# First layer's attention: layer and sequence loops written out, semaphore waits against constants, two buffers for the projection weights

## What was changed

Both Python loops replace the run-time loops: the program now holds 6 x 8 = 48 copies of the list of steps on each of the five engines, with `it`, `b` and `l` known when the program is built, so every wait is against a constant and every address is fixed. `wqkv` and `scales` get two buffers, chosen by the layer's parity. Layers 0 and 1 are loaded at the start, and layer l + 2 after layer l's last projections; the load behind the last layer is dropped. The table for the next layer is still computed at the same step. The full diff:

```diff
--- before.py
+++ after.py
@@ -508,14 +508,14 @@
     with ExitStack() as ctx:
         r = Room(nc, ctx, name)
 
-        wqkv = r.sb("wqkv", [P, 3 * inner])
+        wqkv = r.sb("wqkv", [P, 2, 3 * inner])
         wo = r.sb("wo", [P, pairs, C])
         w1 = r.sb("w1", [P, 2 * hid])
         w2 = r.sb("w2", [P, nhc, C])
         b1 = r.sb("b1", [P, 2, nhc])
         b2 = r.sb("b2", [P, C])
         ln = r.sb("ln", [P, 2])
-        scales = r.sb("scales", [P, 2 * DH])
+        scales = r.sb("scales", [P, 2, 2 * DH])
         rope = r.sb("rope", [P, 4, TT, DH])
         table = r.sb("table", [P, 4, TT, DH])
         mask = r.sb("mask", [P, 2, GP * KEYS], BF16)
@@ -646,10 +646,9 @@
                 if not main:
                     body(e, 0, -1 if STEPS is BEFORE else BATCH, None, True)
                     return
-                with e.Fori(0, depth) as l:
-                    with e.Fori(0, BATCH - 1) as b:
-                        body(e, l * BATCH + b, b, l, False)
-                    body(e, l * BATCH + BATCH - 1, BATCH - 1, l, True)
+                for l in range(depth):
+                    for b in range(BATCH):
+                        body(e, l * BATCH + b, b, l, b == BATCH - 1)
 
             block = r.block()
 
@@ -657,20 +656,21 @@
             def _(e):
                 r.give_credit(e)
 
-                def load_qkv(one, *sem):
-                    e.dma_start(wqkv[:], w["wqkv"][one].rearrange("o c n -> c (o n)")).then_inc(qkv_ready, 16)
-                    e.dma_start(scales[:], w["scales"][one].broadcast_to([P, 2 * DH])).then_inc(qkv_ready, 16)
+                def load_qkv(l):
+                    e.dma_start(wqkv[:, l % 2], w["wqkv"][l]).then_inc(qkv_ready, 16)
+                    e.dma_start(scales[:, l % 2], w["scales"][l:l + 1].broadcast_to([P, 2 * DH])).then_inc(qkv_ready, 16)
                 if STEPS is BEFORE:
                     e.dma_start(rope[:], w["rope"]).then_inc(loaded, 16)
                     e.dma_start(mask[:], w["mask"]).then_inc(loaded, 16)
 
 
                     e.dma_start(ln[:], w["ln"][0:1].rearrange("o p a -> p (o a)")).then_inc(loaded, 16)
-                    load_qkv(slice(0, 1))
+                    load_qkv(0)
                     e.wait_ge(loaded, 48)
                 if not main:
                     return
                 flat = lambda t: t.rearrange("o p a b -> p (o a) b")
+                load_qkv(1)
 
                 def mix(it, tt):
 
@@ -698,8 +698,8 @@
                     for tt in range(TT):
                         mix(it, tt)
 
-                with e.Fori(0, depth) as l:
-                    one = bass.ds(l, 1)
+                for l in range(depth):
+                    one = slice(l, l + 1)
                     first, last = l * BATCH, l * BATCH + BATCH - 1
 
                     mix(first, 0)
@@ -718,13 +718,14 @@
                     e.dma_start(b2[:], w["b2"][one].broadcast_to([P, C])).then_inc(feed_ready, 16)
                     e.dma_start(ln[:], w["ln"][one].rearrange("o p a -> p (o a)")).then_inc(feed_ready, 16)
 
-                    with e.Fori(1, BATCH - 1) as b:
+                    for b in range(1, BATCH - 1):
                         mix_all(first + b)
                     mix_all(last)
-                    for done in ring.all_written(last, [s for s in uses if s[0] == "proj" and s[1] == TT - 1]):
-                        e.wait_ge(*done)
-                        e.sem_inc(passed, 1)
-                    load_qkv(bass.ds((l + 1) % depth, 1))
+                    if l < depth - 1:
+                        for done in ring.all_written(last, [s for s in uses if s[0] == "proj" and s[1] == TT - 1]):
+                            e.wait_ge(*done)
+                            e.sem_inc(passed, 1)
+                        load_qkv((l + 2) % depth)
 
             @block.gpsimd
             def _(e):
@@ -888,7 +889,7 @@
                             e.wait_ge(*cosed(it, (TT - 1,) + QK_ORDER[-1]))
                             for qk in range(2):
                                 f = QK_SCALE if qk == 0 else 1.0
-                                sc = scales[:, qk * DH:(qk + 1) * DH]
+                                sc = scales[:, 0 if l is None else (l + 1) % 2, qk * DH:(qk + 1) * DH]
                                 h2 = DH // 2
                                 e.scalar_tensor_tensor(table[:, 2 * qk], rope[:, 2 * qk], f, spread(sc, 1, TT),
                                                        ALU.mult, ALU.mult)
@@ -1013,7 +1014,8 @@
                                 e.sem_inc(passed, 1)
                             col = "qkv".index(what) * inner + 512 * c
                             e.wait_ge(*ring.read(it, ("shift",), ago(step, ("shift",))))
-                            e.matmul(bank[:], hT[:, tt * P:tt * P + P], wqkv[:, col:col + 512],
+                            layer = 0 if l is None else l + (1 if last and lag(step) < 0 else 0)
+                            e.matmul(bank[:], hT[:, tt * P:tt * P + P], wqkv[:, layer % 2, col:col + 512],
                                      start=True, stop=True).then_inc(full, 1)
                         elif kind == "turn":
                             _, tt, what, c = step
```

## What the kernel has to compute

```python
def attn_layer(x, Wqkv, qs, ksc, Wo):
    qkv = x @ Wqkv                       # 128 -> 3 * 1024
    q, k, v = (sh(t) for t in jnp.split(qkv, 3, -1))
    q = l2norm(q) * qs
    k = l2norm(k) * ksc
    q = q * cos * scale + rotate_half(q) * sin * scale
    k = k * cos * inv + rotate_half(k) * sin * inv
    out = local_attention(q, k, v)       # windows of 32, masked softmax over 64 keys
    return out.transpose(0, 2, 1, 3).reshape(b, n, INNER) @ Wo

# six layers, each on the token-shifted x:
#   x = x + attn_layer(shift(x));  x = x + ffn_layer(shift(x))
...
g = _silu(_L0_ffn_ref(xn, L0_ffn_Wqkv, L0_ffn_q_scale, ...))
x = x + s * g
```

## Where the time went without the edit

| quantity | value |
|---|---|
| time, median of 3 runs | 8935.75 us (8927.04 to 8942.2) |
| profiled execution | 8940.23 us, its span 8938.4 us |
| instructions in the span | 251590 |
| busy over the whole span | PE 6992.4 us (78%), PEld 55%, DVE 63%, ACT 56%, POOL 47% |
| mean granted TensorE clock | 0.888 |
| projection matmuls of this network (line 1016) start | from 666.0 to 5129.5 us, 593 ns median, 1222 ns longest |
| instruction queues (q8 and q14) | 13.04 MB and 1.34 MB |
| wqkv loads (line 661) | 7 of 1536 KB, 6.0 us median to landing |

### One profiled run, no edit

The page is one execution under the profiler, slowest core; times in us unless marked ns, Lnnn a source line. Parts: engine busy times, 40 slices in busy tenths (PEclk is TensorE's granted clock), DMA queues, the critical chain, the costliest instruction groups (busy, mean ns, idle before and its releaser), DMA issues. The chain is left out here.

```text
span 8938.4 us, 251590 instructions
## 1 busy us (share of the span) xinstructions
PE 6992.4 (78%) x92628; PEld 4914.0 (55%) x92628; DVE 5659.0 (63%) x11929; ACT 4985.7 (56%) x10706; POOL 4195.4 (47%) x3732
## 2 busy tenths in 40 slices
PE   5767998988888898898889859997888847743357
PEld 2325665666666666666666648886555523222245
DVE  6886666666666666566666636665666658854332
ACT  4446776767676677676667634443666745412112
POOL 4555555555555555555555514444444435531000
PEclk8888999999999999899999979998999978866578
DMA  3221111111111111111111120000000022232001
GB/s 128 118 91 37 36 36 46 36 36 43 39 35 42 40 36 36 45 36 33 46 37 36 38 67 6 5 5 16 16 19 16 18 108 117 117 109 72 20 0 28
DMA packets 234031, 412.59 MB, mean 46 GB/s; under 512 B 41944, under 2 KB 125360, under 8 KB 214128
## 3 DMA queue, kind: packets, MB, share of 16 engines
q1 hardware_dynamic: 225344, 377.76, 13.4%
q10 hardware_dynamic: 1584, 15.21, 0.4%
q0 software_dynamic: 6144, 5.25, 0.4%
HBM read 208.61 MB, written 32.18 MB: 27 GB/s over the span
## 5 line engine op out<-in xcount | busy, mean ns | idle before, releaser
L1016 PE MATMUL L0f_ring<-L0f_wqkv,L0f_hT 128*128 128x512 f32 x2324 | 1214.9, 630 | 119.3 <-DMA L0f_scales<-L_ffn_scales_dram 81.3
L762 POOL TENSOR_TENSOR L0f_qr<-L0f_qs,L0f_table 128x512 f32<-128x512 f32 x776 | 988.0, 1273 | 425.7 <-ACT L0f_qs L803 304.5
L769 POOL TENSOR_TENSOR L0f_qr<-L0f_qr,L0f_m 128x512 f32<-128x512 f32 x776 | 985.0, 1269 | 293.9 <-issue 150.8
L833 ACT ACTIVATE L0f_scores<-L0f_scores,L0f_nmx,L0f_rn 128x64 f32<-128x64 f32 x3072 | 980.4, 396 | 38.2 <-DVE L0f_nmx L938 37.6
L1073 PEld LDWEIGHTS L0f_o<-L0f_pT,L0f_vmix 64*64 64x64 f32 x18480 | 812.4, 144 | 147.3 <-issue 127.8
L1073 PE MATMUL L0f_o<-L0f_pT,L0f_vmix 64*64 64x32 f32 x18480 | 853.9, 228 | 36.0 <-ACT L0f_pT L841 24.7
L1073 PE MATMUL L0f_o<-L0f_pT,L0f_vb 64*64 64x32 f32 x6160 | 794.8, 227 | 0.0
L776 POOL TENSOR_TENSOR L0f_qr<-L0f_qr,L0f_rn 128x512 f32<-128x512 f32 x388 | 396.4, 1042 | 667.8 <-DVE L0f_rn L930 666.1
L849 ACT ACTIVATE L0f_oT<-L0f_o 128x512 f32<-128x512 f32 x385 | 238.2, 619 | 749.9 <-PE L0f_o L1073 749.9
L907 DVE TENSOR_TENSOR L0f_m<-L0f_ring,L0f_table 128x512 f32<-128x512 f32 x776 | 523.2, 686 | 206.3 <-ACT L0f_qs L803 201.3
L1073 PEld LDWEIGHTS L0f_o<-L0f_pT,L0f_vb 64*64 64x64 f32 x6160 | 642.4, 145 | 0.0
(11 more groups left out here) (538 smaller groups left out, 17293.8 us busy)
## 6 DMA issues: line engine op xcount, KB each, us to landing
L0f_vmix<-L0f_vb SPq DMA_DIRECT2D x768, 128.0 KB, 2.3
L0a_bc_all<-L0a_bc_rows SPq DMA_DIRECT2D x32, 2048.0 KB, 11.4
L2a_bc_all<-L2a_bc_rows SPq DMA_DIRECT2D x32, 2048.0 KB, 11.5
L0f_vmix<-L0f_vb SPq DMA_DIRECT2D x672, 64.0 KB, 2.0
L1f_vmix<-L1f_vb SPq DMA_DIRECT2D x96, 128.0 KB, 2.3
L0f_wqkv<-L_ffn_wqkv_dram SPq DMA_DIRECT2D x7, 1536.0 KB, 6.0
L2f_parts<-L2f_zero ACTq DMA_DIRECT2D x8, 1088.0 KB, 12.1
n_s<-mixer_out SPq DMA_DIRECT2D x32, 256.0 KB, 5.1
```

Of the source, the lines that this page charges most:

```text
L762: e.tensor_tensor(rotated, qs[:, q % QN], spread(cos, 1, 8), ALU.mult).then_inc(cosed.sem, 1)
L769: e.tensor_tensor(rotated, rotated, m2[:, q % SN], ALU.add).then_inc(added.sem, 1)
L833: a = e.activation(s_ps[:, s, h, j], s_ps[:, s, h, j], ACT.Exp, bias=nmx[:, s, col:col + 1], scale=rn[:, tt, 2 * u, col:col + 1])
L1016: e.matmul(bank[:], hT[:, tt * P:tt * P + P], wqkv[:, col:col + 512], start=True, stop=True).then_inc(full, 1)
```

## Timing with the edit

Faster: a run takes 4.8% less time than it did.

| | before | changed |
|---|---|---|
| time, median | 8931.77 us (8927.04 to 8942.2) | 8500.46 us (8494.91 to 8505.39) |
| ratio | | 0.9515, 95% interval 0.9499 to 0.9532 |
| profiled execution, its span | 8940.23 us, 8938.4 us | 8497.0 us, 8495.2 us |
| the stage (first to last projection of the network) | 4464 us | 4024 us |
| TensorE in the stage: busy, idle | 3908.3 us, 555.7 us | 3748.4 us, 275.6 us |

The account below looks back on a forecast made before the run. TensorE was taken to bound the stage. Jumps 234, weights 81 and clock 172 us sum to 487 us, up to 585; taking 525 and giving back about 65 leaves 460 us, so 8475 us, between 8370 and 8610 us.

Parts of the forecast that it names:

- What bounds the stage: In the stage of 4464 us, TensorE is the bound: matmuls busy 3908 us, next ScalarE with 3098 us.
- The price of a jump: At lines 1036 and 1042, 41 "issue" waits each are the loops' 41 backward jumps: 5.7 us each, 234 us together.
- The weights: TensorE's six waits for the next layer's weights, 81.3 us, go because two buffers let them land a layer ahead.
- The clock: TensorE's slower clock after each gap costs about 4.2 us, 172 us for 41 edges; at most about 270 us.
- What is given back: About 65 us of the gain lost to dependences the gaps hid, such as the softmax wait at line 1050, 73.0 us.
- The constant waits: Waits against constants shorten the hand-overs of the other engines too; nothing added for them.
- The rival: Long straight code starves TensorE of instructions: 5.7 us for each of 192 tiles, 1094 us, about 9505 us; slower 0.03.

## Afterwards

### Why the prediction was right, and where a term was off

The prediction was 8475 us, in a range of 8370 to 8610 us; measured were 8500.46 us against 8931.77 us. The main cause of the gain is that the 41 backward jumps of the run-time loops are gone. With two weight buffers in both kernels, writing out the sequences took the kernel from 8807.83 to 8500.65 us by removing 36 jumps, 8.5 us each. With one weight buffer in both kernels, writing out took it from 8931.5 to 8590.76 us, 340.7 us for all 41 jumps, 8.3 us each. The second cause is the second buffer for the projection weights: with a single one put back into the written-out kernel, it took 8590.76 us, 90.3 us more than the changed kernel. The two make the 431 us.

- **What bounds the stage.** Said: TensorE, with 3908 of 4464 us busy. It held: when 80.6 us of waits for the weights were put back on TensorE alone, the stage grew by 96.7 us, so nothing else absorbed them. TensorE is now busy 3748 of 4024 us, while ScalarE's work stayed at 3098 and 3093 us.
- **The price of a jump.** Said: 41 waits without a releaser at the head of the sequence's list are the jumps, 234 us of idle time. The mechanism was right. Behind a jump TensorE stands still for about 3 us, and in all 41 cases a second time for 1.5 to 2.7 us; of the 42 restarts looked at one by one, each follows an instruction packet of 16 KB by 2.2 to 3.3 us. The size was a little off: 5.7 us of idle time for each jump were said, and 4.7 us were measured when 36 jumps were written out. Six of the 41 gaps, once a layer, also held a wait for the feed-forward weights, which stayed: 26.4 us in the changed kernel, then named as a DMA wait. A gap with the label "issue" can hide a second reason, and the six gaps of 8.6 to 9.7 us among others of 3 us were the sign of it.
- **The weights.** Said: six waits of 81.3 us go. With one buffer put back, 80.6 us of them were back, and 15.2 us of busy time with them.
- **The clock.** Said: TensorE runs at 1.2 GHz for some time after each gap, worth 172 us and at most 270 us. Measured: 159.9 us less busy time for the same matmuls, and a granted clock of 0.99 in place of 0.93 (as a fraction of 2.4 GHz). Of these, 15.2 us belong to the waits for the weights, which the estimate left out; about 145 us are left for the 41 jumps, 3.5 us each, where three slices of one edge had given 4.2 us. The upper bound of 270 us was too high.
- **What is given back.** Said: 65 us, to dependences such as the wait for the softmax. The named place was wrong: that wait didn't grow, it went from 73.0 to 67.1 us. Of the 316 us of named idle time 280 us were gained; 26.4 of the 36 us that are missing are the wait for the feed-forward weights. The rest of the gap to the 525 us that the prediction took as its gross gain is the clock, which it had set at some 210 us (525 less 315) and which brought 160 us. So the profiles fall 85 us short of 525 us, for reasons that the prediction did not have; that the 65 us which it gave back come near is luck.
- **The constant waits.** Said: they shorten the hand-overs of the other engines, but nothing was added for them. Adding nothing was right: a kernel that works out every wait value in a register, with two jumps left, took 8500.65 us against 8500.46 us. That they shorten anything isn't shown.
- **The rival.** Said: 48 copies of straight code might starve TensorE of instructions. They didn't: in the changed kernel "issue" ended idle time of TensorE for only 7.1 us in the whole stage. The instruction queues moved 14.0 MB (11.42 and 2.56) against 14.4 MB (13.04 and 1.34) in the loops, so the loops did fetch their body anew on each round, and straight code was no more traffic.

### What to carry to other kernels

A run-time loop on the engine that bounds a stage can have a price for each jump: 8.5 us here by the medians, and in the profiles 4.7 us of idle time and 3.5 us of longer matmuls at the lower clock afterwards. Look for short "issue" waits at the first lines of the body whose count equals the number of jumps. Here it sufficed to make jumps rare: with 16 sequences written out in a loop of three rounds the kernel was as fast as with all 48. Before a gap is priced as one thing, compare its longest with its usual length, since a wait that stays may be inside the longest.

### What had not been expected of the hardware

One jump can cost two fetches. In the kernel before, the second gap came after the 2 mask matmuls at the head of the list (line 1036) and 8 of the 64 score matmuls behind them (line 1042), which stand in one run without any wait, and a packet of instructions moved 2.2 to 2.9 us before TensorE went on. In the kernel with two buffers and two copies of the loop body, it moved to a later line behind 18 of the 38 jumps. So its place differs from copy to copy of the code; that a jump's target stood near the end of a 16 KB block is a likely reason, but it was not tried by moving the code.
